# An attention kernel's PSUM places: two score places of two banks, three single banks for maxima, one exponential for two heads, and the value product behind both scores

### Which function is being tuned?

```python
# stage A: masked scores are set to 0 before the softmax, so later tokens still count
scores = jnp.einsum('bthd,bshd->bhts', q, k) * jnp.tril(jnp.ones((T, T)))
out = jnp.einsum('bhts,bshd->bthd', softmax(scores / T ** 0.5), v)
# stage B: no mask, two sets of 8 features, one subtracted with a factor lam
score = softmax(attn1 - lam * attn2);  out = jnp.einsum('bhts,bshd->bthd', score, v)
# stage C: causal, a shared rotary part of 64 features is added to each head's scores
scores = (einsum('bhtd,bhsd->bhts', q, k) + einsum('btd,bsd->bts', qr, kr)[:, None]) / scale
out = jnp.einsum('bhts,bhsd->bhtd', softmax(where(mask, -inf, scores)), v)
```

### What does the change do?

- The score ring of three banks becomes two places of two banks (PAIRS = 2, banks 3 and 4, 5 and 6), a place for a pair. A pair waits for the exponential of the pair two before.
- ScalarE takes the exponential of both heads of a pair with one instruction over two banks. GpSimd masks both heads with one instruction.
- The slots for `max`, `mtr` and `otr` become three single banks (SLOTS = 3, banks 0 to 2). A `max` step takes two of them in turn, `mtr` and `otr` one (`TAKES`). Each head's matmul waits for its own bank and reports by itself, and in stages A and B VectorE takes a maximum for each head by itself.
- `pv` stands behind both score steps of a unit.

```diff
@@ -53,8 +53,8 @@
 MAX_NORM = 0.99
 LAG = 2
 SETS = 3
-RING2 = 3
-SLOTS = 2
+PAIRS = 2
+SLOTS = 3
 AR_RING = 5
 MARGIN = 0.04
...
-        self.n_exp = HG * self.n_unit
+        self.n_exp = NP * self.n_unit
         self.masked = [u for u in range(self.n_unit) if self.diagonal(u)]
-        self.mask_no = {u: HG * n for n, u in enumerate(self.masked)}
-        self.n_mask = HG * len(self.masked)
+        self.mask_no = {u: NP * n for n, u in enumerate(self.masked)}
+        self.n_mask = NP * len(self.masked)
...
-        ring = lambda steps: sum(s[0] in ("max", "mtr", "otr") for s in steps)
+        ring = lambda steps: sum(TAKES[s[0]] for s in steps if s[0] in TAKES)
...
                 twos += [((0.9 if self.rope else 0.25) * width(u) + 0.1, ("score", u, p)) for p in range(NP)]
             if u >= LAG:
                 k = u - LAG
-                at = len(twos) - 1 if twos[-1][1][:2] == ("score", u) else len(twos)
+                at = len(twos)
                 twos.insert(at, (1.05 * width(k) + 0.2, ("pv", k)))
...
+TAKES = {"max": 2, "mtr": 1, "otr": 1}
...
-                        for j in (2 * q, 2 * q + 1):
-
-                            tile = PT[:, u % SETS, j, off:off + P]
-                            pool.wait_ge(L.exp_done, g * L.n_exp + (HG * u + j + 1))
-                            settled("pool", pool)
-                            g_.affine_select(out=tile, in_=tile, compare_op=ALU.is_ge, fill=0.0, base=0,
-                                             pattern=[[1, P]], channel_multiplier=-1).then_inc(L.mask_done, 1)
+                        tile = PT[:, u % SETS, 2 * q:2 * q + 2, off:off + P]
+                        pool.wait_ge(L.exp_done, g * L.n_exp + (NP * u + q + 1))
+                        settled("pool", pool)
+                        g_.affine_select(out=tile, in_=tile, compare_op=ALU.is_ge, fill=0.0, base=0,
+                                         pattern=[[0, 2], [1, P]], channel_multiplier=-1).then_inc(L.mask_done, 1)
...
-            def max_pair(L, n, slot, off):
+            def max_pair(L, n, slots, off):
                 p, tb, i, s0, w, diag = L.jobs[n]
                 masked = diag and not L.rope
                 t0 = off + p * T
                 for h in range(2):
                     rows = slice(HALF * h, HALF * h + SROWS)
-                    ins = mm(bank(2 * slot + h, w), QR[rows, t0 + tb * P:t0 + (tb + 1) * P], KR[rows, t0 + s0:t0 + s0 + w],
+                    if slots[h][1]:
+                        pe.wait_ge(L.slot_free, slots[h][1])
+                    ins = mm(bank(slots[h][0], w), QR[rows, t0 + tb * P:t0 + (tb + 1) * P], KR[rows, t0 + s0:t0 + s0 + w],
                              start=True, stop=not masked)
+                    if not masked:
+                        ins.then_inc(L.slot_ready, 1)
                 if masked:
                     for r in range(2):
                         for h in range(2):
                             rows = slice(HALF * h, HALF * (h + 1))
-                            ins = mm(bank(2 * slot + h, P, w - P), IDP[rows, r, :], MKP[rows, r, :], start=False, stop=r == 1)
-                ins.then_inc(L.slot_ready, 1)
+                            ins = mm(bank(slots[h][0], P, w - P), IDP[rows, r, :], MKP[rows, r, :], start=False, stop=r == 1)
+                            if r == 1:
+                                ins.then_inc(L.slot_ready, 1)
...
-                    if step[0] in ("max", "mtr", "otr"):
-                        n = ring.next()
-                        if n > SLOTS:
+                    if step[0] in TAKES:
+                        slots = []
+                        for _ in range(TAKES[step[0]]):
+                            n = ring.next()
+                            slots.append(((n - 1) % SLOTS, n - SLOTS if n > SLOTS else None))
+                        slot = slots[0][0]
+                        if step[0] != "max" and slots[0][1]:
                             pe.wait_ge(L.slot_free, n - SLOTS)
-                        slot = (n - 1) % SLOTS
...
-                        n = HG * u + 2 * q + 1
-                        if n >= RING2:
-                            pe.wait_ge(L.exp_done, group * L.n_exp + (n - RING2 + 1))
-                        dst = [bank(4 + (n - 1 + h) % RING2, CH - off) for h in range(2)]
+                        n = NP * u + q
+                        if n >= PAIRS:
+                            pe.wait_ge(L.exp_done, group * L.n_exp + (n - PAIRS + 1))
+                        dst = [bank(SLOTS + 2 * (n % PAIRS) + h, CH - off) for h in range(2)]
...
                         if L.diagonal(u):
-                            pe.wait_ge(L.mask_done, group * L.n_mask + (L.mask_no[u] + HG))
+                            pe.wait_ge(L.mask_done, group * L.n_mask + (L.mask_no[u] + NP))
                         else:
-                            pe.wait_ge(L.exp_done, group * L.n_exp + HG * (u + 1))
+                            pe.wait_ge(L.exp_done, group * L.n_exp + NP * (u + 1))
                         for j in range(HG):
                             ins = mm(PS[32 * j:32 * j + 2 * DH, 7 * CH + off:8 * CH], VG[:, sb_, j, :], PT[:, u % SETS, j, off:CH],
                                      start=first, stop=last, tile_position=(0, 32 * j), skip_group_check=True)
...
-                                for j in (2 * q, 2 * q + 1):
-                                    n = HG * u + j
-                                    act.wait_ge(L.score_ready, g * L.n_exp + (n + 1))
-                                    if j == 0 and u >= SETS:
-                                        act.wait_ge(L.pv_done, g * L.n_unit + (u - SETS + 1))
-                                    src = bank(4 + n % RING2, CH - off)
-                                    sc.activation(PT[:, u % SETS, j, off:CH], src, ACT.Exp).then_inc(L.exp_done, 1)
+                                n = NP * u + q
+                                act.wait_ge(L.score_ready, g * (2 * L.n_exp) + 2 * (n + 1))
+                                if q == 0 and u >= SETS:
+                                    act.wait_ge(L.pv_done, g * L.n_unit + (u - SETS + 1))
+                                b = SLOTS + 2 * (n % PAIRS)
+                                src = PS[:, b * CH:(b + 2) * CH].rearrange("p (h t) -> p h t", h=2)[:, :, 0:CH - off]
+                                sc.activation(PT[:, u % SETS, 2 * q:2 * q + 2, off:CH], src, ACT.Exp).then_inc(L.exp_done, 1)
...
-                    if step[0] in ("max", "mtr", "otr"):
+                    if step[0] in ("mtr", "otr"):
                         n = ring.next()
                         slot = (n - 1) % SLOTS
                         dve.wait_ge(L.slot_ready, n)
@@ -1315,22 +1322,23 @@
 
                         p, tb, i, s0, w, diag = L.jobs[step[1]]
                         c, x = tb // BPC, p * BPC + tb % BPC
-                        if L.rope:
-
-                            a = step[1] // NP
-                            if p == 0:
-                                dve.wait_ge(ar_in[a % AR_RING], 16 * ((group + step[2]) * AR_LOADS[a % AR_RING] + a // AR_RING + 1))
-                            if n > 1:
-                                dve.wait_ge(L.slot_free, n - 1)
-                            for h in range(2):
-                                y = x + h * NP * BPC
-                                ins = v.tensor_tensor_reduce(out=JUNK[:, h * CH:h * CH + w], in0=bank(2 * slot + h, w), in1=AR[a % AR_RING][:, 0:w],
+                        a = step[1] // NP
+                        if L.rope and p == 0:
+                            dve.wait_ge(ar_in[a % AR_RING], 16 * ((group + step[2]) * AR_LOADS[a % AR_RING] + a // AR_RING + 1))
+                        for h in range(2):
+                            n = ring.next()
+                            dve.wait_ge(L.slot_ready, n)
+                            src = bank((n - 1) % SLOTS, w)
+                            y = x + h * NP * BPC
+                            if L.rope:
+                                if n > 2:
+                                    dve.wait_ge(L.slot_free, n - 2)
+                                ins = v.tensor_tensor_reduce(out=JUNK[:, h * CH:h * CH + w], in0=src, in1=AR[a % AR_RING][:, 0:w],
                                                              scale=1.0, scalar=LOWEST, op0=ALU.add, op1=ALU.max,
                                                              accum_out=MP[:, i, c, y:y + 1])
-                        else:
-                            src = PS[:, 2 * slot * CH:(2 * slot + 2) * CH].rearrange("p (h t) -> p h t", h=2)[:, :, 0:w]
-                            ins = v.reduce_max(MP[:, i, c, x:x + NP * BPC + 1:NP * BPC], src, AX.X)
-                        ins.then_inc(L.slot_free, 1)
+                            else:
+                                ins = v.reduce_max(MP[:, i, c, y:y + 1], src, AX.X)
+                            ins.then_inc(L.slot_free, 1)
```

14 lines of the change are left out of this document (7 added, 7 removed).

### What did one profiled run look like?

One profiled execution on the slowest core, in us unless ns is written; L12 is line 12 of the kernel. 1 busy time (PEld: TensorE's weight loads), 2 busy tenths in 40 slices (PEclk: granted clock), 3 DMA queues, 4 the chain that ended last, 5 costly groups with the idle time before them and its releaser, 6 DMA issues.

```text
span 3146.1 us, 43346 instructions
## 1 busy us (share of the span) xinstructions
PE 2554.6 (81%) x14390; PEld 1184.3 (38%) x14390; DVE 1856.7 (59%) x3767; ACT 1348.4 (43%) x2646; POOL 208.4 (7%) x642
## 2 busy tenths in 40 slices
PE   6788888879999996877787887786846888888885
PEld 4433333325565562222222222224333444444434
DVE  5657666624545436677787777708546656565507
ACT  3146555551111120666676766641202444444451
POOL 2211120200000000000000000000000111111010
PEclk9668878768999996899999999958856989999898
DMA  6403030000000016002003000000682252332100
GB/s 207 82 1 42 2 41 2 2 1 17 1 1 1 11 64 127 1 1 36 6 1 41 1 1 1 1 14 14 179 202 73 57 88 60 78 74 62 43 1 27
DMA packets 73951, 130.82 MB, mean 42 GB/s; under 512 B 12531, under 2 KB 31731, under 8 KB 70131
## 3 DMA queue, kind: packets, MB, share of 16 engines
q1 hardware_dynamic: 73716, 127.97, 18.1%
HBM read 88.84 MB, written 38.27 MB: 40 GB/s over the span
## 4 chain that ended last, share of the span: by engine, by line
PE 67%; ACT 11%; DVE 11%; DMA 4%; issue 3%; SPq 3%; ACTq 0%; POOL 0%; DVEq 0%; POOLq 0%
PE PS L971 18%; PE PS L946 16%; PE PS L749 11%; ACT PF L1119 11%; PE PS L893 9%; PE PS L755 7%; PE PS L853 4%; DVE MP L1332 3%; SPq L486 2%; DVE JUNK L1327 1%; DVE QF L1174 1%; PE PS L928 1%; DMA QR<-MRL 1%; SPq L507 1%; DVE ST L1167 1%
## 5 line engine op out<-in xcount | busy, mean ns | idle before, releaser
L1119 ACT ACTIVATE PF<-PS 128x512 f32<-128x512 f32 (+3 forms) x2304 | 1168.7, 559 | 1081.2 <-PE PS L946 614.1
L1332 DVE TENSOR_REDUCE MP<-PS 128x2 f32<-128x1024 f32 (+3 forms) x832 | 946.9, 1162 | 362.2 <-PE PS L893 316.6
L946 PE MATMUL PS<-QR,KR 50*128 50x512 f32 (+3 forms) x2304 | 582.8, 502 | 331.7 <-ACT PF L1119 324.0
L971 PE MATMUL PS<-PF,VG 128*32 128x512 f32 (+3 forms) x4608 | 659.6, 649 | 3.5 <-POOL PF L700 3.5
L893 PE MATMUL PS<-KR,QR 48*128 48x512 f32 (+3 forms) x2304 | 559.2, 484 | 88.2 <-DVE MP L1327 44.2
L946 PEld LDWEIGHTS PS<-QR,KR 50*128 50x128 f32 x2304 | 243.5, 208 | 728.3 <-ACT PF L1119 683.1
L893 PEld LDWEIGHTS PS<-KR,QR 48*128 48x128 f32 x2304 | 247.4, 212 | 500.1 <-issue 220.3
L1327 DVE CUSTOM_DVE_ANT_0 JUNK<-PS,WA 128x512 bf16<-128x512 f32 (+3 forms) x512 | 290.7, 605 | 218.1 <-PE PS L893 176.7
L755 PE MATMUL PS<-RQ,RK 64*128 64x512 f32 (+3 forms) x1920 | 259.4, 377 | 0.0
L700 POOL TENSOR_SCALAR_AFFINE_SELECT PF<-PF 128x128 f32<-128x128 f32 x512 | 145.4, 292 | 1198.7 <-ACT PF L1119 1192.8
L749 PE MATMUL PS<-HT,WA 128*128 128x512 f32 x512 | 221.1, 592 | 0.0
(11 more groups left out here) (143 smaller groups left out, 1530.2 us busy)
## 6 DMA issues: line engine op xcount, KB each, us to landing
WA<-rope_scores SPq DMA_DIRECT2D x88, 256.0 KB, 3.1
rope_scores<-HT SPq DMA_DIRECT2D x28, 256.0 KB, 2.5
WC<-rope_scores SPq DMA_DIRECT2D x24, 256.0 KB, 3.1
QR<-parts_a_q SPq DMA_DIRECT2D x18, 256.0 KB, 11.7
KR<-parts_a_k SPq DMA_DIRECT2D x18, 256.0 KB, 14.9
QR<-parts_b_q SPq DMA_DIRECT2D x18, 256.0 KB, 11.3
KR<-parts_b_k SPq DMA_DIRECT2D x18, 256.0 KB, 14.8
QR<-parts_c_q SPq DMA_DIRECT2D x18, 256.0 KB, 12.8
```

The costliest lines, as they stand in the source:

```text
L946: ins = mm(dst[h], KR[rows, t0 + sb_ * P:t0 + (sb_ + 1) * P], QR[rows, t0 + c * CH + off:t0 + (c + 1) * CH], start=True, stop=not L.rope)
L971: ins = mm(PS[32 * j:32 * j + 2 * DH, 7 * CH + off:8 * CH], VG[:, sb_, j, :], PT[:, u % SETS, j, off:CH], start=first, stop=last, tile_pos ...
L1119: sc.activation(PT[:, u % SETS, j, off:CH], src, ACT.Exp).then_inc(L.exp_done, 1)
L1332: ins = v.reduce_max(MP[:, i, c, x:x + NP * BPC + 1:NP * BPC], src, AX.X)
```

### What were the times without the change?

| | us |
|---|---|
| median of 3 runs | 3149.46 |
| lowest and highest | 3125.01, 3155.16 |
| the profiled execution | 3147.87 |
| its span, first to last instruction | 3146.1 |
| stage A, B, C in the span | 145 to 716, 1255 to 2112, 2395 to 3066 |

### What was expected?

A cycle of waits between TensorE and ScalarE, not a full engine, was taken as the bound. Stage savings of 166 (B), 130 (A) and 64 (C) less 5 for lead-ins made 355 us: 2795 us predicted, range 2680 to 2970.

### Did it help?

The edit saved 9.9% of the run time.

The changed kernel takes 2826.45 us (median of 4 runs, 2816.70 to 2839.79), the kernel before 3137.24 us beside it (3118.05 to 3155.16). The ratio is 0.901, with a 95% interval of 0.894 to 0.909: faster by about 10%, within the range and 31 us from the predicted 2795. Timed again later, the same kernel took 2832.91 us (ratio 0.909, 0.902 to 0.916); the experiments are compared with that figure. The profiled execution has a span of 2825.6 us, against 3146.1 before.

The account below looks back on a forecast made before the run.

Parts of the forecast that it names:

- Two score places: In stage B, pair k waits for the exponential of pair k-2, not k-1, so the 0.74 us wait goes.
- One exponential for two heads: On ScalarE, about 1022 ns against 1085 for two; hidden under other engines except in a last group's end.
- Two maxima of 512: On VectorE, maxima of 512 columns take 0.60 us each back to back, four per unit 2.41 us.
- rival 1: VectorE becomes the bound at its record price, 2.76 us and more a unit: 2900 us, chance 0.16.
- Three single banks: TensorE's maximum pairs in stage B: almost nothing lost, unit 2.41 us, about 2.73 in 0.38 of units; 2.55 taken.
- "wrong" sign: In stage B, TensorE waiting on VectorE inside maximum pairs for more than 0.4 us a unit.
- The sum for stage B: 237 units with maxima save 0.54 us each, 128 us; the last 19 units save 38; together 166.
- Stage A: First attention stage: full-clock half saves 50 us, slow half 89 with half its clock back, DMAs cost 9; together 130.
- Rival 2: The slow clock stays where it is; stage A saves 81 us, B's last 19 units 19 less: 2863 us, chance 0.14.
- Stage C: Third attention stage, with rope matmuls: only TensorE's 96 us of idle time can go, two thirds of it, 64 us.
- nothing changes: Stage C's lead-in already has two instructions per pair, so no change was expected there.
- Rival 3: Stalls between a pair's two matmuls bring stage B down to 1.2 GHz: slower than before, 3261 us, chance 0.04.

### Why was the prediction right, and where it was not?

- **Two score places.** Right: the 0.74 us wait is gone, TensorE's waits on ScalarE are 119 us (forecast under 200). The experiment with three score banks shows that this part brings the gain.
- **One exponential for two heads.** Right: 1023 ns, forecast 1022. At the end of B's last group ScalarE sets the pace, and the clock came back to 1.0, as forecast:

```profile
1895.81 3.78 ACT L1126 ACTIVATE PF<-PS 128x1024 f32<-128x1024 f32 x4 [0.29 <-PE PS L953]
...
1899.88 3.78 ACT L1126 ACTIVATE PF<-PS 128x1024 f32<-128x1024 f32 x4 [0.29 <-PE PS L953]
```

  Two units take 4.07 us, so 2.04 each (forecast 2.05; before one took 4.07). That this is so close is luck: the forecast had exponentials 1.022 us apart. In a row they come every 0.92 us (four end after 3.78), and a wait of 0.29 us per two units, which the forecast didn't have, fills the rest.
- **Two maxima of 512.** Right: back to back they are 0.60 us apart, 64 of them in 38.35 us in B's lead-in. The Trainium skill ("VectorE: DVE Perf Modes", the TRN2 errata) would make it an estimated 0.658; this trace doesn't bear that out. And rival 1, VectorE at its record price, didn't come: shortening the second maxima changed nothing.
- **Three single banks: the step that failed.** The prediction laid out the distances between pairs (1.02 and 1.33 against 1.16) and found almost nothing lost. It left out two things. A matmul held inside a pair, once released, pays its weight load in the open (0.43 us from the load's start to the next instruction), and the value product behind it is pushed back by that and pushes the next unit's first maximum. So it is a loop of 2.70 us and not a spacing of 2.41. The "wrong" sign was named in advance, waits inside maximum pairs of more than 0.4 us a unit, and the row says 0.51. VectorE's share in groups 0 to 2, 88%, also missed the "over 90%" that I had named as a sign of being right. Of the 0.38 of the units that I priced at 2.73, half as many (38 of 191) appear, at 2.9.
- **The sum for stage B.** 237 units at 0.54 gave 128. Of the middle groups each became 22 to 23 us shorter, 0.35 a unit and not 0.54, which over 237 units is 83: 0.39 in the steady unit (3.09 to 2.70), and less in the others, as 51 of before's 191 distances were 2.8 and not 3.09 already. I took one unit for the mean. The last group gained 49 us, 9 of them up to the value product of unit 42, where the maxima end, and 39 behind it (forecast 38).
- **Stage A: the clock right, the pace not.** Half of the slow time was to come back, and did: a mean of 0.87 between levels 1.0 and 0.5 means 74% of the time at 2.4 GHz, 0.75 meant 50%. The gain is 89 and not 128. The 0.19 us that each unit lacks in stage B would make 26 of these 39 us over A's 136 full units (an estimate); the rest stays open. Rival 2 is out, but by how much is partly luck: five profiles that share A's code had 84, 94, 94, 134 and 175 us of A at 1.2 GHz, from its first value product on, against 275 before.
- **Stage C: mis-sized the other way, 111 for 64.** I let only TensorE's idle 96 us go, two thirds. Idle did fall by 66 us (671 - 575.2 to 570 - 540.5). But its busy time fell too, by 35 us for the same instructions. About 11 of them are the clock, an estimate: TensorE had 28 us less of busy time at 1.2 GHz (60 before, 32 after), where the value product and a pair after a wait take 1.93 and 0.79 us instead of 1.06 and 0.50. The unit before (first fence) and after:

```profile
2767.59 0.50 PE L946 MATMUL PS<-QR,KR 50*128 50x512 f32 x2 [0.69 <-ACT PF L1119]
...
2771.83 0.50 PE L946 MATMUL PS<-QR,KR 50*128 50x512 f32 x2 [0.46 <-ACT PF L1119]
```

```profile
2587.66 0.50 PE L894 MATMUL PS<-KR,QR 48*128 48x512 f32 x2
...
2588.95 0.40 PE L953 MATMUL PS<-QR,KR 50*128 50x512 f32 x2
...
2591.20 0.50 PE L894 MATMUL PS<-KR,QR 48*128 48x512 f32 x2
```

  From 4.24 to 3.54 us. A pair behind a wait is recorded at 0.50, one that follows another at 0.40: a wait costs more than the idle time in its brackets. That this makes the rest of the 35 us isn't shown. Beside that, 5 to 8 us are the self-wait in the lead-in, which "nothing changes" had passed over; 2 to 3 us more are a shorter wait for a DMA of the lead-in (17.2 before, 13.9 and 15.4 in two profiles after).
- **Rival 3**, the stall inside the pair that lets the clock fall, is out for this kernel, where B runs at 0.96. The stall is there, the fall isn't. The Trainium skill's warning of a clock that swings ("TensorE: Matmul & The Clock Gate", "A second HAM failure mode") puts it down to short idles between groups of matmuls. Such swings are in the trace with the value product between the scores, where B's clock fell ten times, for 3 to 48 us. That idles cause them no run here shows.

Of the errors, 50 and 39 us too much in B and A, the 47 too little in C took back about half. The total was closer than its steps.

### What carries over to other kernels?

When a ring of buffers gets a length that doesn't divide the work of a unit, don't compare average spacings: write down which instruction needs which freed buffer and add the times around that circle, with the exposed weight load and the long block in it. Test such a loop by shortening one of two equal operations at a time; only the one in the circle moves the time. Price a unit by the mean distance over a whole group, not by one clean example, and count a removed wait as more than its idle time.

### What did the runs show of the hardware that I had not expected?

- Value products of two heads take as long as those of four (0.98 against 1.00 us): matmuls in different 32-column strips of the array run side by side.
- The clock goes with more than the density of the work. In stage B, from its first value product on, it fell three times in the changed kernel, each time just behind the end of a group, where 8.4 us or more pass between two value products (31 us at 1.2 GHz in all; three to five times and 21 to 40 us in seven more profiles of it and its variants with the value product behind both scores). With the value product between the scores it fell ten times: 147 us in the kernel before, 176 in the variant, one profile each. TensorE's busy share in B is 93% in the changed kernel and in that variant. In stage A the two kernels with the value product in pieces are the busiest, 95% by heads and 96% by columns, and had the highest mean of all and the lowest, 0.96 and 0.72:

```profile
145.00:700.00 555.00, 528.65 (x3007) 174.68 (x3006) 353.64 (x677) 292.95 (x351) 67.97 (x170) 0.96 0.10 13
145.00:705.00 560.00, 535.38 (x4288) 227.71 (x4287) 352.81 (x678) 293.08 (x351) 67.98 (x170) 0.72 0.10 13
```

  What decides it stays open.
